# First layer: the one-hots built, turned and copied one slot further ahead of the keys' products

## What was changed

All four engines' lists are edited; no instruction is added or taken away. VectorE builds the one-hots of group g + 3 at the end of slot g, behind the last sum, where it built those of g + 2 in the middle of the slot. TensorE turns the one-hots of g + 2 in slot g, behind the third sum, where it turned those of g + 1 ahead of that sum; the first half of the keys' products now stands ahead of the third sum, and the second half ahead of the fourth. ScalarE copies the one-hots of g + 2 behind the third scaling, where it copied those of g + 1 behind the second (behind the first in the first slot of a chunk).

```diff
--- before.py
+++ after.py
@@ -796,29 +796,26 @@
 
                 act.wait_ge(tables_set, 1)
                 copy_hot(0)
+                copy_hot(1)
                 for g in range(GR + LAG - 1):
                     v = g - (LAG - 1)
                     if v >= 0:
                         if v % PER == 0:
                             exponentials(v // PER)
                         scale_v(v, 0)
-                        if v % PER > 0:
-                            scale_v(v, 1)
-                    if g + 1 < GR:
-                        copy_hot(g + 1)
-                    if v >= 0:
-                        if v % PER == 0:
-                            scale_v(v, 1)
-                            if v > 0:
-                                fade_of(v // PER)
+                        scale_v(v, 1)
+                        if v % PER == 0 and v > 0:
+                            fade_of(v // PER)
                         if v < SHARED:
                             scale_v(v, 2)
-                        if v < SHARED:
-                            scale_v(v, 3)
                     if g < len(KEYS_IN_SLOT):
                         for T in range(keys_by[g], keys_by[g + 1]):
                             act.wait_ge(keys_done, T - KEYS_AHEAD + 1)
                             A.copy(kx[:, T, :], sum_bank[T % 3][:, 0:D]).then_inc(keys_kept, 1)
+                    if g + 2 < GR:
+                        copy_hot(g + 2)
+                    if 0 <= v < SHARED:
+                        scale_v(v, 3)
                     if g < NG:
                         zero_acc(g)
                     if g % PER == 1 and g < GR:
@@ -909,6 +906,7 @@
                 pe.wait_ge(tables_set, 1)
                 tiles = load_node_tiles(pe, 0)
                 turn_hot(0)
+                turn_hot(1)
                 for m in range(PAIRS):
                     spread_k(0, m, tiles)
                 for g in range(GR + LAG):
@@ -923,12 +921,8 @@
                         turn_rows(g // PER - 1)
                     if v >= 0:
                         sum_v(v, 1)
-                    if g + 1 < GR:
-                        turn_hot(g + 1)
                     if chunk_begins:
                         carry_back(g // PER - 1)
-                    if v >= 0:
-                        sum_v(v, 2)
                     if g < len(KEYS_IN_SLOT):
                         for T in range(keys_by[g], keys_by[g + 1]):
                             make_keys(T)
@@ -938,12 +932,16 @@
                         if Q * (g + 2) > KEYS_AHEAD and g < LAG:
                             pe.wait_ge(keys_kept, min(NT, Q * (g + 2)) - KEYS_AHEAD)
                         spread_k(g + 1, 0, tiles)
+                    if v >= 0:
+                        sum_v(v, 2)
+                    if g + 2 < GR:
+                        turn_hot(g + 2)
                     if chunk_ends:
                         turn_scores(g // PER)
+                    if g + 1 < GR:
+                        spread_k(g + 1, 1, tiles)
                     if v >= 0:
                         sum_v(v, 3)
-                    if g + 1 < GR:
-                        spread_k(g + 1, 1, tiles)
                     if v + 1 > 0 and (v + 1) % PER == 0 and v + 1 < GR:
                         spread_fade((v + 1) // PER)
                     if g % PER == 2 and g < GR:
@@ -1062,6 +1060,7 @@
                 V.tensor_copy(top[:, 0:1], starts[:, 0:1]).then_inc(tables_set, 1)
                 build(0)
                 build(1)
+                build(2)
                 tiles = coming = load_node_tiles(dve, 0)
                 for g in range(GR + LAG):
                     v = g - LAG
@@ -1084,14 +1083,14 @@
                         mask(g // PER)
                         if v >= 0:
                             add_sum(v, 1, tiles)
-                        if g + 2 < GR:
-                            build(g + 2)
                         scan_on(g // PER)
                         if v >= 0:
                             add_sum(v, 2, tiles)
                         scan_back(g // PER)
                         if v >= 0:
                             add_sum(v, 3, tiles)
+                        if g + 3 < GR:
+                            build(g + 3)
                         continue
                     if g < GR:
                         multiply(g, 0)
```

## The computation

```python
q, k, v = (feat @ W.T + b).reshape(n, 4, 64)      # for Wq, Wk, Wv
e  = einsum('ehd,ehd->eh', q[src], k[dst]) * scale
ex = exp(e - segment_max(e, dst)[dst])
sa = ex / segment_sum(ex, dst)[dst]
agg = segment_sum(sa[:, :, None] * v[src], dst)
```

## Baseline

| | |
|---|---|
| time, median of 3 (lowest to highest) | 1535.38 us (1530.99 to 1545.99) |
| the profiled execution, its span | 1535.33 us, 1533.4 us |
| busy over the span: PE, DVE, ACT, POOL | 80%, 69%, 58%, 55% |
| busy from 600 to 700 us: PE, DVE, ACT, POOL | 81.81, 78.55, 73.51, 64.27 us |
| ACT `scale_v` (L795) | 1720, 431.7 us |
| ACT `copy_hot` (L752) | 110, 63.8 us, idle before them 169.1 us |
| DVE `build` (L960) | 110, 75.1 us |
| POOL gathers of this layer (L734) | 440, 439.0 us, idle before them 342.0 us |

### Profiler output for the unedited kernel

One profiled execution on the slowest core, in us unless ns is written; L12 is line 12 of the kernel. 1 busy time (PEld: TensorE's weight loads), 2 busy tenths in 40 slices (PEclk: granted clock), 3 DMA queues, 4 the chain that ended last, 5 costly groups with the idle time before them and its releaser, 6 DMA issues. The chain is left out here.

```text
span 1533.4 us, 22240 instructions
## 1 busy us (share of the span) xinstructions
PE 1219.5 (80%) x5219; PEld 908.1 (59%) x5219; DVE 1065.6 (69%) x2575; ACT 885.9 (58%) x2613; POOL 836.3 (55%) x864
## 2 busy tenths in 40 slices
PE   6874887877878778878888776498878888898876
PEld 5662666655656656656664464376666666666644
DVE  5760687887887778878788895366656565666656
ACT  2121686777777777778786483355555555655530
POOL 3026166666665566666660205466666666666660
PEclk9987899999998999999999987699999999999998
DMA  6137166666665566666664013233333333333342
GB/s 181 64 132 208 30 184 169 183 184 180 171 185 154 161 181 174 176 169 185 176 179 127 6 42 118 70 90 98 87 97 94 94 97 91 98 95 93 93 123 64
DMA packets 78766, 195.69 MB, mean 128 GB/s; under 512 B 15690, under 2 KB 34546, under 8 KB 78644
## 3 DMA queue, kind: packets, MB, share of 16 engines
q0 software_dynamic: 54000, 169.58, 40.1%
q1 hardware_dynamic: 21134, 21.50, 4.4%
q10 hardware_dynamic: 3510, 3.20, 0.6%
HBM read 180.98 MB, written 13.24 MB: 127 GB/s over the span
## 5 line engine op out<-in xcount | busy, mean ns | idle before, releaser
L734 POOL DMA_INDIRECT ring<-qv_tab,v_src x440 | 439.0, 998 | 342.0 <-PE bank L868 155.4
L1468 POOL DMA_INDIRECT y_ring<-y_tab,e_idx x381 | 372.5, 978 | 271.7 <-issue 98.2
L795 ACT ACTIVATE ring<-ring 128x65 f32<-128x65 f32 x1720 | 431.7, 336 | 0.0
L1617 DVE SCALAR_TENSOR_TENSOR kx<-bank,rdeg,kx 128x256 f32 x440 | 212.6, 483 | 223.4 <-PE bank L1567 143.3
L1567 PE MATMUL bank<-y_ring,hot 128*128 x880 | 265.7, 418 | 115.7 <-DVE hot L1578 48.5
L854 PE MATMUL bank<-kx,hotT 128*128 x880 | 253.5, 415 | 91.9 <-issue 52.1
L1502 ACT ACTIVATE src_hot<-src_off,piece_id 128x640 fp32r<-128x640 f32 x175 | 144.5, 826 | 233.0 <-PE bank L1548 123.6
L1567 PEld LDWEIGHTS bank<-y_ring,hot 128*128 128x128 f32 x880 | 166.0, 202 | 188.7 <-issue 161.7
L868 PE MATMUL bank<-ring,hot 128*128 128x265 f32 x880 | 270.4, 407 | 9.0 <-issue 4.1
L1548 PE MATMUL bank<-y_parts,src_hot 128*128 128x512 f32 x875 | 275.5, 447 | 1.2 <-ACT src_hot L1503 0.8
L854 PEld LDWEIGHTS bank<-kx,hotT 128*128 128x128 f32 x880 | 171.8, 204 | 153.0 <-issue 127.6
(11 more groups left out here) (269 smaller groups left out, 977.5 us busy)
## 6 DMA issues: line engine op xcount, KB each, us to landing
ring<-qv_tab,v_src POOLq DMA_INDIRECT x440
qv_tab<-qv_out SPq DMA_DIRECT2D x25, 264.0 KB, 2.0
y_ring<-y_tab,e_idx POOLq DMA_INDIRECT x381
y_tab<-acc SPq DMA_DIRECT2D x12, 256.0 KB, 2.6
out_dram<-kx ACTq DMA_DIRECT2D x24, 128.0 KB
xs<-in_x_dram SPq DMA_DIRECT2D x4, 640.0 KB, 12.7
kx<-in_x_dram SPq DMA_DIRECT2D x4, 640.0 KB
src_i<-in_src_dram SPq DMA_DIRECT2D x35, 64.0 KB
```

The lines of the kernel that those rows point to most:

```text
L734: pool.indirect_dma_start(one_step(r, 0, PITCH), None, qv_tab, bass.IndirectOffsetOnAxis(ap=v_src[:, r:r + 1], axis=0)).then_inc(got[r % R ...
L795: A.activation(part, part, ACT.Copy, scale=one_step(r, EX + h, EX + h + 1)).then_inc(scaled, 1)
L1468: pool.indirect_dma_start(y_ring[:, e % RH, :], None, y_tab, bass.IndirectOffsetOnAxis(ap=e_idx[:, e:e + 1], axis=0)).then_inc(y_got[e % R ...
L1617: V.scalar_tensor_tensor(row, bank[r % SB][:, 0:D], rdeg[:, bass.ds(tiles[r % U], 1)], row, ALU.mult, ALU.add).then_inc(sums_added, 1)
```

## On the chip

Run time went up by 0.58%.

| | before | after |
|---|---|---|
| median | 1535.58 us (38 runs) | 1544.21 us (38 runs) |
| ratio, 95% interval | | 1.0058 (1.0041 to 1.0075) |
| profiled execution | 1535.33 us | 1548.87 us |

The change makes the kernel 0.6% slower, 8.6 us by the medians.

A forecast was written before the change was run, and what follows sets the result against it. TensorE was taken to set the pace in ordinary slots, the chain from scores to maximum around the scans. 1535 us less 46 us gained there plus 8 us lost around scans gave 1497 us, range 1468 to 1532 us.

The forecast's parts named there:

- The wait ahead of the products should go nearly whole: Ordinary slots, ahead of the keys' products: TensorE's wait for ScalarE's copy, 0.8 us in each of 110 slots, nearly vanishes.
- In the ordinary slots TensorE sets the pace: Ordinary slots of the layer's loop: 5.5 us falls by 0.6 us, 2.1 us a chunk, 46 us over 22 chunks.
- The moved build: Around each chunk's scan: VectorE loses a 0.68 us filler, giving back up to 0.4 us a chunk, 8 us.
- The rival: Products' gap gains nothing; third sum, turning and lost filler lengthen chunks' chains: 37 us, 1572 us; slower by over 1%: 0.12.

## Review

### Why the prediction was wrong

The forecast was 1497 us, 38 us less: 46 us gained in the ordinary slots of the chunks, 8 us lost around their scans. Measured were 8.6 us more.

**Main cause.** The change moves three things, and two of them cost what the third gains. On one chip, the changed kernel without its lookahead, which leaves only the builds at the end of VectorE's slot and the sums behind the products, took 1594.30 us against 1572.05 us of the kernel before, ratio 1.0193. With the lookahead it took 1574.78 us: the lookahead gained 1.5%, some 20 to 24 us. With the lookahead and the sums back ahead of the products it took 1557.09 us, 0.57% faster than before. So the order of the sums decides the sign: with the lookahead and the late builds in place it costs 1.0%.

The place of the loss is the third addition of a slot. VectorE's idle time ahead of the four additions, over the whole loop, summed from the instructions' times in the traces, stretches over 0.05 us (us):

| | first | second | third | fourth |
|---|---|---|---|---|
| before | 13.9 | 4.0 | 11.8 | 28.7 |
| changed | 0.8 | 3.2 | 46.2 | 39.4 |
| before, builds late alone | 5.7 | 5.1 | 47.9 | 47.0 |
| changed, on the chip of the three times above | 2.1 | 3.4 | 49.2 | 51.3 |
| changed, sums put back, same chip | 2.1 | 3.6 | 18.2 | 48.5 |

Before, a build of 0.68 us stood between the second and the third addition and covered the way of the third sum; now the two stand back to back, and the third sum comes later, behind half of the products. Putting the sums back takes 31 us off the third addition's wait, 22 of them in the first slots of the chunks, and 15 to 18 us off the kernel.

**"The wait ahead of the products should go nearly whole":** right in direction. TensorE's wait ahead of the keys' products fell from 79.3 to 35.6 us in 600 us, and the part put down to ScalarE's copy vanished.

**"In the ordinary slots TensorE sets the pace", so 0.6 us less a slot, 46 us:** this step failed. Half of the wait went, and the slots stayed: the three ordinary slots of a chunk (all but its first and last), from VectorE's first multiplication in one slot to that in the next, took 16.72 us together, 16.89 before, and a chunk 30.85 us, 30.56 before. VectorE idled as long as before (118 us before, 117 us after, in the slots of groups 10 to 104): ahead of its additions 90.0 us over the loop and not 59.2, and less elsewhere. On one chip the lookahead gained 20 to 24 us in place of 46, and not where the forecast had it: the ordinary slots took 16.66 us without it and 16.81 us with it, while the last slot of a chunk fell from 9.66 to 6.79 us, since the first scan waited 18.6 us in 600 us and not 61.0 us; the first slot rose from 6.96 to 8.70 us.

**The moved build, "up to 8 us":** mis-sized, and in the wrong place. The forecast saw the build only as a filler ahead of the scan, once a chunk. It is a filler in every slot. Moved alone in the kernel before, it cost 3.3%: 1580.17 against 1536.10 us. The three ordinary slots of a chunk then took 19.02 us, and the last, with the scan, 6.22 us, 0.44 us less than before. Part of the cost is plain: 0.30 us in each ordinary slot, since the pair of additions takes 0.64 us without a build between them, where the build added 0.60 us to 0.34. The rest goes with longer waits ahead of the third and fourth additions, in the table above (on the two chips the kernel before took 1535.58 and 1536.10 us); what lengthens the fourth was not separated.

**The order of the sums** had no term in the forecast's sum. Alone, in the kernel before, it cost 2.2% (1605.35 against 1575.93 us). In the changed kernel, on one chip, it lengthens the first and last slots of a chunk by 1.7 us together and shortens the three ordinary ones by 0.7 us.

**The parts do not add up:** builds late 3.3%, sums later 2.2%, both 1.9%, each against the kernel before on the chip of its own batch. Each seems to shift where the other's wait would have stood. So the lookahead's gain has no one size either: 1.5% with the sums behind the products; with the builds late and the sums in their old places the ratio goes from 1.0328 without it to 0.9943 with it, 3.8%, though on two chips.

**The rival** held that the idle time ahead of the products is matrix work whose end is modelled too early, so that nothing is gained there, and that the third sum and the turning, now ahead of the turning of the scores, lengthen each chunk's chain: 37 us more. It misread the lists: both stood ahead of the turning of the scores before, too. And something was gained, the lookahead's 1.5%. But it pointed at two right places. The first and last slots of a chunk did become longer, by 0.45 us a chunk (7.39 to 7.94 and 6.66 to 6.56 us), 10 us over 22 chunks. And TensorE's reports, the semaphore updates by which other engines learn that a matmul is done, do come late. With GpSimd's gathers replaced by plain loads of consecutive rows, the turnings' reports came 0.29 us after the start of their last matmul, in all 88 that the trace recorded from 200 to 650 us; with gathers, in the kernel before, the median of 59 was 0.87 us and the longest 5.4 us. But this did not decide the change: with plain loads, and prompt reports, the changed kernel was slower still, 1442.92 against 1408.35 us, and a chunk 26.96 against 25.43 us. VectorE is busy 96% there (250 to 350 us, kernel before). With the sums put back as well, a chunk took 26.00 us.

Not settled: how the 1.9% of the two moves splits, since their costs depend on each other; what the lookahead would gain with the builds where they were, which was not tried; and why reports come late under gathers.

### What to carry to other kernels

An idle stretch ahead of one engine's instruction is a gain only if the loop through all engines has no second wait as long behind it: follow what that instruction's end releases, and price the engine that is busiest. When work is moved in an in-order list, ask what it was covering where it stood; a build between two dependent additions, moved away alone, cost 3.3%. And where a change moves several things, test them alone and in pairs, since their costs need not add up, and keep what pays: the changed kernel with the sums in their old order was 0.57% faster than the kernel before.

### What the runs showed of the hardware

While GpSimd issues gathers one behind the other, engines that wait for TensorE can start long after the matmul's recorded end. Ahead of the loop GpSimd fills a ring with the rows of 36 steps, one gather about every 1.26 us. The changed kernel there, TensorE's key products, ScalarE's copies of them and two of the gathers, from the timeline:

```profile
121.37 0.28 PE L841 MATMUL bank<-bias_parts,ones_b 3*128 3x256 bf16 x1
122.64 0.28 PE L841 MATMUL bank<-bias_parts,ones_b 3*128 3x256 bf16 x1
123.91 0.28 PE L841 MATMUL bank<-bias_parts,ones_b 3*128 3x256 bf16 x1
...
147.04 0.37 ACT L814 COPY kx<-bank 128x256 f32<-128x256 f32 x1 [18.53 <-remote]
148.91 0.95 POOL L734 DMA_INDIRECT ring<-qv_tab,v_src  x1 [0.30 <-issue]
150.17 0.95 POOL L734 DMA_INDIRECT ring<-qv_tab,v_src  x1 [0.30 <-issue]
156.15 0.65 ACT L814 COPY kx<-bank 128x256 f32<-128x256 f32 x2 [8.73 <-remote]
```

The product that ended at 121.65 is copied at 147.04, and the next two at 156.15, after the last gather: 25 to 33 us late, with ScalarE idle. It is not so each time: in the same run of gathers the product that started at 116.66 was copied at 116.97. The kernel before with plain loads of SyncE:

```profile
116.61 0.28 PE L839 MATMUL bank<-bias_parts,ones_b 3*128 3x256 bf16 x1
...
116.92 0.37 ACT L816 COPY kx<-bank 128x256 f32<-128x256 f32 x1 [1.06 <-PE bank L839]
```

The copy starts 0.31 us after the product's start, and the others of this stretch, up to 145 us, start 0.31 or 0.32 us after theirs. The whole kernel took 1408.35 us with plain loads against 1575.93 us: that bounds what the gathers cost, of which these late starts are a part. Whether the matmul itself ended late or its signal was held back, and whether GpSimd's instruction, the gathered addresses or something else does it, was not separated. The Trainium skill, "Perfetto Trace Analysis", section "Tensor Engine Instruction (MATMUL, LD_WEIGHTS)", says that a matmul's end in the profile is estimated, and that the write's acknowledgement and the spread of the semaphore come after it. The traces agree that the recorded end is not when a waiting engine learns of it: the copy started 0.03 us after that end with plain loads, and 25 to 33 us after it with gathers.
